# Attention, the routed network's light end and its heavy start: operations reordered, score written directly, batch 1's row choice moved

### What is the reference?

```python
x = x + attention(layernorm(x))          # 8 batches, 512 tokens, 256 channels, 32 heads, ReLU linear attention
x = x + routed_ffn(layernorm(x))
x = x + hawk(layernorm(x))               # gated linear recurrence
x = x + routed_ffn(layernorm(x))         # the same network again

def routed_ffn(x):
    light_out = ffn(x, gamma_light, ...)                       # 128 hidden units, every token
    s = einsum('bnd,d->bn', x, routing_token)
    b = -relu(s)
    for _ in range(50):
        a = EPS * log(8) - EPS * logsumexp((s + b) / EPS)
        b = -relu(s + a)
    scores, idx = top_k(exp((s + a + b) / EPS), 256)           # 256 of a batch's 512 tokens
    routed_out = ffn(x[idx], gamma_heavy, ...)                 # 1024 hidden units
    return light_out + zeros.at[idx].set(routed_out)
```

### Which lines change?

In attention TensorE transposes the normalised batch b+2 before it projects batch b, with a wait that keeps the transpose banks free, and VectorE splits b+2 before it adds the residual of b. Scores are accumulated straight into `g.score`, without a copy. In the light block the routing exponentials are worked in place in PSUM. At its end ScalarE takes the logarithm and the last exponential before the split of batch 7 and the gelu of batch 6; TensorE makes the keys' transposes, then batch 7's up product, then spreads batch 0's ranks, and last makes both down products. The ranks, row numbers and gather of batch 1 move from the light block to the start of the heavy block.

```diff
@@ attention_phase, TensorE @@
         def _(pe):
             def turn(n, src, ready, done):
                 pe.wait_ge(ready, T * (n + 1))
+                if src is w.xn and not (isinstance(n, int) and n < 2):
+                    pe.wait_ge(s.a_pilo, KC * (n - 1))
                 for k in range(KC):
                     for t in range(T):
                         mm = nc.tensor.transpose(tp[k][:, t * P:(t + 1) * P], src[:, t, k * P:(k + 1) * P], g.ident[:, :])
@@ -338,9 +340,9 @@
                 turn(b, w.pi, s.a_pi, s.a_tpi)
                 if more:
                     keys_values(b + 1, range(1, T))
-                project(b)
                 if far:
                     turn(b + 2, w.xn, s.a_xn, s.a_tp)
+                project(b)
 
             pe.wait_ge(ws.c_id, 5)
             turn(0, w.xn, s.a_xn, s.a_tp)
@@ -509,9 +511,9 @@
                 split_pi(b)
                 if prev:
                     ffn_moments(nc, v, b - 1, g, w.xp, s.a_ffn)
-                residual(b)
                 if far:
                     split_x(b + 2)
+                residual(b)
 
             nc.vector.memset(w.kv[:, :, :, P:], 1.0).then_inc(s.a_ones, 1)
             v.wait_ge(ws.ld_x0, 16)
@@ -659,9 +661,7 @@
     for t in range(T):
         v.wait_ge(step, base + 2 * T + 1 + t)
         nc.vector.scalar_tensor_tensor(xp[:, :], xs[t], u.mv[:, t, 0:1], g.token[:, :], ALU.subtract, ALU.mult,
-                                       accum_out=u.s4[:, t:t + 1]).then_inc(step, 1)
-    v.wait_ge(step, base + 3 * T + 1)
-    nc.vector.tensor_copy(g.score[:, cols], u.s4[:, :]).then_inc(step, 1)
+                                       accum_out=g.score[:, bass.ds(b * T + t, 1)]).then_inc(step, 1)
     wait_apart(v, g.loaded, step, base + FFN_STEPS)
 
 
@@ -762,7 +762,7 @@
     with ExitStack() as ctx:
         w = tensors(ctx, nc, f"l{f}_",
                     gf=([P, PAIR, N], F32), gh=([P, PAIR, N], F32R), gl=([P, PAIR, N], F32R), yt_h=([P, KC, N], F32R), yt_l=([P, KC, N], F32R),
-                    row=([B, N], F32), kth=([B, 1], F32), u=([B, 2], F32), u0=([B, 1], F32), parts=([B, PARTS], F32), lu=([B, PARTS], F32), log=([B, 1], F32),
+                    row=([B, N], F32), kth=([B, 1], F32), u=([B, 2], F32), u0=([B, 1], F32), parts=([B, PARTS], F32), lu=([B, PARTS], F32),
                     A=([B, 1], F32), top=([B, 1], F32), minus=([P, P], F32R))
         yt_h, yt_l = [[part[:, :].rearrange("p (k n) -> p k n", k=KC), spare[:, :, :]] for part, spare in ((kept.rows_h, w.yt_h), (kept.rows_l, w.yt_l))]
         junk = kept.ind[0:B, :]
@@ -774,6 +774,7 @@
         hid = banks(ctx, nc, f"l_hid{f}", 1)[0]
         rank_rows = banks(ctx, nc, f"l_exp{f}", 1)[0]
         exps = rank_rows[0:B, :]
+        log = exps[:, 0:1]
         out = banks(ctx, nc, f"l_out{f}", 2)
         st, kc, bc = out[0], rank_rows, rank_rows
         n0 = B * f
@@ -847,8 +848,7 @@
                     down(b - 2, b % PAIR)
                 if b + 1 < B:
                     turn(b + 1, (b + 1) % PAIR)
-                up(b, b % PAIR)
-            down(B - 2, 0)
+                    up(b, b % PAIR)
             pe.wait_ge(r.r_step, base + STEPS)
             for t in range(T):
                 mm = nc.tensor.transpose(kc[:, t * B:(t + 1) * B], kept.key[:, t * P:(t + 1) * P], g.ident[0:B, 0:B])
@@ -857,9 +857,10 @@
             for t in range(T):
                 mm = nc.tensor.transpose(bc[:, t * P:(t + 1) * P], kept.col[:, 0, t:t + 1].broadcast_to([P, P]), g.ident[:, :])
             mm.then_inc(r.r_first, 1)
+            up(B - 1, 1)
+            spread_ranks(nc, pe, f, 0, rank_rows, s, g, kept)
+            down(B - 2, 0)
             down(B - 1, 1)
-            spread_ranks(nc, pe, f, 0, rank_rows, s, g, kept)
-            spread_ranks(nc, pe, f, 1, rank_rows, s, g, kept)
 
         @block.sync
         def _(sp):
@@ -903,7 +904,7 @@
 
             def exponents(i):
                 act.wait_ge(r.r_step, before_window(i) + 1)
-                nc.scalar.activation(exps, d[:, :], ACT.Exp, scale=1.0 / EPS_ROUTE).then_inc(r.r_exp, 1)
+                nc.scalar.activation(exps, exps, ACT.Exp, scale=1.0 / EPS_ROUTE).then_inc(r.r_exp, 1)
 
             def logarithm(i):
                 act.wait_ge(r.r_step, before_window(i) + 1 + STEPS_IN + PARTS)
@@ -921,20 +922,22 @@
             last.then_inc(s.f_y, 1)
             for b in range(B):
                 hi_y(b, b % PAIR)
-                if b > 0:
+                if 0 < b < B - 1:
                     gelu(b - 1, (b - 1) % PAIR)
                 if b == WINDOW_END:
                     logarithm(0)
                     exponents(1)
+                if b == B - 1:
+                    logarithm(WINDOWS - 1)
+                    act.wait_ge(r.r_step, base + STEPS - 3)
+                    nc.scalar.activation(exps, d[:, :], ACT.Exp, scale=1.0 / EPS_ROUTE).then_inc(r.r_exp, 1)
                 lo_y(b, b % PAIR)
                 if b >= PAIR:
                     take(b - 2)
-            logarithm(WINDOWS - 1)
-            act.wait_ge(r.r_step, base + STEPS - 3)
-            nc.scalar.activation(exps, d[:, :], ACT.Exp, scale=1.0 / EPS_ROUTE).then_inc(r.r_exp, 1)
             act.wait_ge(r.r_kt, f + 1)
             nc.scalar.activation(kept.col[:, :, :].rearrange("p b t -> p t b"), kc[:, 0:B * T].rearrange("p (t b) -> p t b", t=T),
                                  ACT.Copy).then_inc(r.r_kcol, 1)
+            gelu(B - 2, 0)
             gelu(B - 1, 1)
             take(B - 2)
             take(B - 1)
@@ -944,7 +947,7 @@
             def window(i):
 
                 n = before_window(i)
-                nc.vector.tensor_scalar(d[:, :], w.row[:, :], w.top[:, 0:1], CAP * EPS_ROUTE, ALU.subtract, ALU.min).then_inc(r.r_step, 1)
+                nc.vector.tensor_scalar(exps, w.row[:, :], w.top[:, 0:1], CAP * EPS_ROUTE, ALU.subtract, ALU.min).then_inc(r.r_step, 1)
                 if i == 0:
                     ffn_scales(nc, v, f, 1, g, scale, r.r_scale, r.r_root)
                 v.wait_ge(r.r_exp, (WINDOWS + 1) * f + i + 1)
@@ -961,9 +964,9 @@
                 nc.vector.tensor_scalar(w.parts[:, 2:3], u, FAR, 1.0, ALU.mult, ALU.min).then_inc(r.r_step, 1)
                 n = n + PARTS
                 v.wait_ge(r.r_ln, WINDOWS * f + i + 1)
-                nc.vector.reduce_sum(w.log[:, :], w.lu[:, :], AX.X).then_inc(r.r_step, 1)
+                nc.vector.reduce_sum(log, w.lu[:, :], AX.X).then_inc(r.r_step, 1)
                 v.wait_ge(r.r_step, n + 1)
-                nc.vector.scalar_tensor_tensor(w.A[:, :], w.log[:, :], EPS_ROUTE, w.top[:, :], ALU.mult, ALU.add).then_inc(r.r_step, 1)
+                nc.vector.scalar_tensor_tensor(w.A[:, :], log, EPS_ROUTE, w.top[:, :], ALU.mult, ALU.add).then_inc(r.r_step, 1)
                 v.wait_ge(r.r_step, n + 2)
                 nc.vector.tensor_scalar(w.top[:, :], w.A[:, :], -LOG_U0 * EPS_ROUTE, None, ALU.add).then_inc(r.r_step, 1)
                 v.wait_ge(r.r_step, n + 3)
@@ -1003,11 +1006,6 @@
             coefficients(nc, v, f, 0, s, kept)
             v.wait_ge(r.r_const, CONSTS * (f + 1))
             chosen_rows(nc, v, f, 0, 0, rank_rows, s, kept)
-            v.wait_ge(r.r_next, 16 * (f + 1))
-            for t in range(T):
-                rank(nc, v, f, 1, t, kept.keys[:, 1, :], s, g, kept)
-            coefficients(nc, v, f, 1, s, kept)
-            chosen_rows(nc, v, f, 1, 1, rank_rows, s, kept)
 
         @block.gpsimd
         def _(pool):
@@ -1061,7 +1059,6 @@
             pool.wait_ge(s.f_ys0, 16 * PAIRS * (f + 1))
             pool.wait_ge(s.f_ys1, 16 * PAIRS * (f + 1))
             gather_rows(nc, pool, f, 0, 0, token_rows, s, kept)
-            gather_rows(nc, pool, f, 1, 1, token_rows, s, kept)
 
 
 def rank(nc, v, f, b, t, keys, s, g, kept):
@@ -1218,6 +1215,7 @@
                 down(b, par, 1)
 
             turn(0, 0)
+            spread_ranks(nc, pe, f, 1, rank_rows, s, g, kept)
             steps(body)(pe)
             down(B - 1, 1, 2)
             down(B - 1, 1, 3)
@@ -1321,7 +1319,11 @@
                 if prev2:
                     moments(b - 2)
 
+            v.wait_ge(r.r_next, 16 * (f + 1))
+            ranks(1, range(T))
+            coefficients(nc, v, f, 1, s, kept)
             lo_gathered(0, 0)
+            chosen_rows(nc, v, f, 1, 1, rank_rows, s, kept)
             v.wait_ge(r.r_all, 16 * (B - 2) * (f + 1))
             steps(body)(v)
             combine(B - 2)
@@ -1360,6 +1362,7 @@
                     gather_rows(nc, pool, f, b + 2, par, token_rows, s, kept)
                 join(b)
 
+            gather_rows(nc, pool, f, 1, 1, token_rows, s, kept)
             steps(body)(pool)
             if hawk_ln is not None:
                 pool.wait_ge(s.b_x, T)
```

More of the change, by code:

```diff
@@ L45 @@
 ROW_STEPS = 2 * T + 1
-FFN_STEPS = 3 * T + 2
+FFN_STEPS = 3 * T + 1
 HALF_STEPS = 6
@@ L165, in build @@
         ln_a = tensors(ctx, nc, "ln_a_", **moments, nb=([P, T], F32))
```

(2 more changed lines are left out.)

### What did one profiled run look like?

How to read it: one execution, slowest core, us unless ns; L and a number is a source line. 1 busy time by engine, 2 the same in 40 slices (tenths; PEclk the granted TensorE clock), 3 DMA queues, 4 the chain that set the end, 5 groups by cost and what they waited for, 6 DMA issues and landing times. The chain is left out here.

```text
span 866.0 us, 13219 instructions
## 1 busy us (share of the span) xinstructions
PE 681.3 (79%) x4168; PEld 604.3 (70%) x4168; DVE 645.8 (75%) x1552; ACT 472.6 (55%) x868; POOL 360.8 (42%) x287
## 2 busy tenths in 40 slices
PE   3999888938854999955989999998934794599992
PEld 2788777826744999954768777786733684499992
DVE  5568998588943598874549999999978885457843
ACT  4434333228852555532677898887552794255560
POOL 4832442029611545533154346533333951055442
PEclk9999999968886999996998999999975887699997
DMA  9101000003220112111000000000000312013334
GB/s 344 71 18 55 0 0 0 1 0 122 74 86 25 62 62 85 67 56 36 1 0 2 1 2 0 0 0 1 1 0 1 137 59 92 19 61 116 117 122 145
DMA packets 28608, 44.17 MB, mean 51 GB/s; under 512 B 2304, under 2 KB 23296, under 8 KB 27920
## 3 DMA queue, kind: packets, MB, share of 16 engines
q1 hardware_dynamic: 25344, 35.16, 11.8%
q0 software_dynamic: 3072, 8.39, 2.9%
q10 hardware_dynamic: 144, 0.02, 0.0%
HBM read 26.76 MB, written 16.81 MB: 50 GB/s over the span
## 5 line engine op out<-in xcount | busy, mean ns | idle before, releaser
L1246 ACT ACTIVATE h_gh<-h_hid,g_vec 128x256 fp32r<-128x256 f32 x128 | 61.1, 477 | 93.4 <-PE h_hid L87 93.4
L1290 DVE TENSOR_TENSOR h_gl<-h_hid,h_gh 128x512 fp32r<-128x512 f32 x64 | 44.1, 689 | 52.2 <-ACT h_hid L1247 41.9
L954 DVE SCALAR_TENSOR_TENSOR k_ind<-l_exp,l_u,l_kth 8x512 f32<-8x512 f32 x100 | 73.9, 739 | 4.8 <-ACT l_exp L906 1.3
L87 PE MATMUL h_hid<-h_yg_h,g_w_h 128*128 128x256 f32 x256 | 75.2, 294 | 2.8 <-DVE h_yg_l L1282 2.8
L1784 POOL TENSOR_TENSOR h_si<-h_si,h_xc 128x512 f32<-128x512 f32 x21 | 34.9, 1681 | 100.3 <-ACT h_si L1582 100.3
L87 PE MATMUL h_acc<-g_w_h,h_gh 128*128 128x256 f32 x256 | 72.3, 282 | 2.1 <-DVE h_gl L1290 2.1
L87 PE MATMUL h_hid<-h_yg_h,g_w_l 128*128 128x256 f32 x256 | 73.7, 288 | 0.0
L87 PE MATMUL h_hid<-h_yg_l,g_w_h 128*128 128x256 f32 x256 | 73.6, 287 | 0.0
L87 PE MATMUL h_acc<-g_w_l,h_gh 128*128 128x256 f32 x256 | 72.1, 282 | 0.0
L87 PE MATMUL h_acc<-g_w_h,h_gl 128*128 128x256 f32 x256 | 72.1, 282 | 0.0
L1127 POOL DMA_INDIRECT k_y<-tokens,k_to_gather x32 | 35.1, 1095 | 83.2 <-DVE k_to_gather L1117 43.8
(11 more groups left out here) (327 smaller groups left out, 2358.4 us busy)
## 6 DMA issues: line engine op xcount, KB each, us to landing
tokens<-k_y SPq DMA_DIRECT2D x16, 512.0 KB, 2.8
k_keys<-tokens SPq DMA_DIRECT2D x16, 512.0 KB, 4.1
k_keys<-key_rows SPq DMA_DIRECT2D x14, 256.0 KB, 4.4
out<-g_x SPq DMA_DIRECT2D x7, 512.0 KB, 3.5
g_x<-in_x SPq DMA_DIRECT2D x2, 1536.0 KB, 12.1
raw_ff<-in_w SPq DMA_DIRECT2D x2, 1152.0 KB, 17.1
raw_ff<-in_gw SPq DMA_DIRECT2D x1, 1152.0 KB, 4.9
g_x<-in_x SPq DMA_DIRECT2D x2, 512.0 KB, 5.3
```

The costliest lines, as they stand in the source:

```text
L87: mm = nc.tensor.matmul(out, st, mv, start=first and n == 0, stop=last and n == len(flat) - 1, skip_group_check=True)
L954: nc.vector.scalar_tensor_tensor(junk, exps, u, w.kth[:, 0:1].broadcast_to([B, N]), ALU.min, ALU.mult, accum_out=w.u[:, (j + 1) % 2:(j + 1 ...
L1246: nc.scalar.activation(w.gh[:, p, u % 2, :], whole, ACT.Gelu, bias=g.b1[:, u:u + 1])
L1290: nc.vector.tensor_tensor(w.gl[:, p, :, :], hid[p][:, :].rearrange("p (u s) -> p u s", u=2), w.gh[:, p, :, :].bitcast(F32), ALU.subtract). ...
```

### What were the times without the change?

| what | value |
|---|---|
| median of 3 runs | 862.88 us (861.52 to 865.51) |
| the profiled execution's own time | 867.75 us |
| its span in the profile | 866.0 us |
| mean granted TensorE clock | 0.898 |
| TensorE busy | 681.3 us (79%) |
| VectorE busy | 645.8 us (75%) |
| ScalarE busy | 472.6 us (55%) |
| GpSimd busy | 360.8 us (42%) |
| 246 to 272 us (light end to heavy start, first network) | TensorE 7.89, VectorE 11.28, ScalarE 5.43, GpSimd 6.06 us busy; granted clock 0.62 |
| 712 to 746 us (the same in the second network) | TensorE 14.55, VectorE 14.24, ScalarE 12.12, GpSimd 6.67 us busy; granted clock 0.67 |

### What was expected?

The prediction took the light-to-heavy passage, ordered by one chain from routing row to block's end, and attention as the places of gain: 862.9 - 13 (6.5 us, twice) - 2 for attention, about 848 us, range 841 to 856.

### What happened to the run time?

New time over old: 0.9698, so faster.

The kernel took 838.86 us (median of 4 runs, 837.47 to 839.43) against 864.19 us before (median of 4, 861.52 to 869.28). The ratio is 0.9698, 95% interval 0.9649 to 0.9746: 22 to 30 us less, with 26 in the middle (25.3 by the two medians). The forecast was 848 us, 841 to 856.

The account below looks back on a forecast made before the run.

Parts of the forecast that it names:

- the chain from the logarithm over the ranks to the gathers and the block's end: Light end: routing row, logarithm and exponential, ranks, rows, gathers and block's end set when TensorE begins the heavy part.
- VectorE's wait for the logarithm: Light end: VectorE sat idle 4.10 us for the logarithm and should get it about 3.7 us sooner.
- batch 0's rows: Light end: batch 0's row choice, which waited 4.68 us for ranks, comes near 249.8 instead of 255.65.
- The light ends: End of the light part in both routed networks: net gain 6.5 us, twice, is 13.
- the start of the heavy part: After the light block's end: heavy transposes start near 259.3 instead of 269.59.
- the last "take": Light end: the last take ends near 258, before the heavy transposes near 259.3.
- batch 1's rank comparisons: Heavy start: four comparisons, 0.8 us each, precede the first product, which starts 4.3 us after the block, not 2.5.
- batch 1's late gather: Heavy part: batch 1's gather lands about 2 us too late for its transposes, leaving net 6.5 us a network.
- Attention: Attention stage: shrinking waits for the mask and the removed score copy give 2 us in all.
- waits for the normalised rows: Attention: TensorE's 10.0 us of waits for the split input become waits for the normalised input, about as long.
- waits for the masked products of VectorE: Attention: TensorE's waits for the mask, 4.5 us, should shrink; part of the 2 us.
- A small score copy goes: Attention: removal of a small score copy, without its own size, within the 2 us in all.

### Why was the prediction wrong: right way and right place, too small by 10 us?

The main cause of the gain is the end of the light part, in both networks: with the new order there and the move of batch 1's choice of rows to the heavy part alone, the kernel took 848.2 us against 865.0, 16.8 us less. The other 9 us lie outside the light ends, where the forecast had 2. There the largest single part is a copy of four numbers a partition, removed by writing the routing scores directly: that alone gave 10.1 us.

- **The direction, and what bounds the kernel there.** The forecast said that the chain from the logarithm over the ranks to the gathers and the block's end sets when the heavy part starts. That held. The first heavy product came 33.5 us after the routing steps before and 23.0 after. VectorE's wait for the logarithm fell from 4.10 to 0.27 us, close to the 3.7 us forecast, and batch 0's rows were chosen 11.1 us after the routing steps, where the forecast had 11.2 and it was 17.1 before.
- **The light ends: 6.5 us each was forecast, 13 in all; 16.8 was measured.** The mis-sized term is the start of the heavy part, put 10.3 us earlier. Counted from the end of the routing steps it came 12.0 us earlier (31.0 to 19.0 us). The step that failed is the last copy of light outputs out of PSUM by ScalarE (the last "take"), forecast near 258 us: that time fits two down products run wholly at the low clock. Before the change batch 6's down product ran at 0.28 us a matmul; then TensorE waited, last 3.28 us for the low part of batch 7's gelu, and made batch 7's down product at 0.41 us a matmul but for the first, until 254.39 us. After it, the up product, the ranks and both down products follow without a gap from 239.51 us on, and from 244.96 us the matmuls take 0.28. These are bias matmuls of the two down products after the change:

```profile
244.56 0.41 PE L833 MATMUL l_tp<-g_b2l,g_ones 128*128 128x256 f32 x1
...
245.20 0.28 PE L833 MATMUL l_tp<-g_b2l,g_ones 128*128 128x256 f32 x1
...
247.55 0.28 PE L833 MATMUL l_tp<-g_b2l,g_ones 128*128 128x256 f32 x1
```

  The last take ended at 248.95 us, 16.6 us after the routing steps, where the forecast had 19.4 (258 less 238.6). By the two paces in these rows, 0.21 and 0.12 us from start to start, the 23 matmuls at the higher clock make about 2.2 of these 2.8 us, an estimate. Of the 2.8 us 1.1 were lost again: TensorE restarted 2.4 us after the last take, where the forecast had 1.3. The granted clock of the whole stretch from the keys' transposes to the first heavy product, whose levels are 1.2 and 2.4 GHz, was 0.62 before and 0.73 after. The Trainium skill, TensorE: Matmul & The Clock Gate, "Part 1: The HAM clock gate", describes a clock that falls with an idle engine and rises with sustained work; by that rule, the trace agrees (0.41 us a matmul behind the wait of 3.28 us, 0.28 in the gapless run).
- **What is given back.** The forecast took 1.8 us from each network for batch 1's rank comparisons ahead of the first heavy product, and 2 for batch 1's late gather. The first cost 1.4: the 12.0 us at the start of the heavy part were 10.6 at the first product. The gather was late, by 2.73 us for TensorE in the first network and 2.51 in the second:

```profile
262.60 1.11 PE L1170 MATMUL h_yg<-g_ident,k_y 128*128 128x128 f32 x4 [2.73 <-DMA k_y<-tokens,k_to_gather]
```

  Of the 10.6 us 8.5 were left at batch 2's ranks, a loss of 2.1. This term was right.
- **Attention: 2 us forecast for its new order and the copy together.** With the new order alone (a batch transposed before the projection, split before the residual) the kernel took 862.6 us against 865.0, 2.4 less and within the noise. TensorE's 10.0 us of waits for the low part of the split input became 10.0 us of waits for the normalised rows, as forecast, and its waits for the masked products of VectorE, 4.5 us before, were 3.6 with the whole change.
- **"A small score copy goes" is the step that failed outright.** It had no size of its own in the forecast, only a share of the 2 us. With the scores written directly and nothing else changed the kernel took 855.3 us against 865.4, 10.1 less (6.7 to 13.1 by the interval). The copy is busy 0.17 us undisturbed, but in attention it took 2.07 to 2.36 us in five cycles and ended each time with an addition of GpSimd; the split that TensorE waits for stood behind it. Its waits for the split fell from 10.0 to 3.0 us. The forecast read the wait of TensorE and did not ask what VectorE had done just before. No run kept the copy and took GpSimd's addition away from it.
- **The exponentials and the logarithm's sum in PSUM had no term in the sum.** Alone they took the kernel from 865.4 to 860.7 us, 4.7 less (1.6 to 6.1 by the interval); 3.1 of it are seen in the light parts, where two operations that GpSimd had held went from 1.38 and 1.27 us to 0.14 and 0.74.
- **The parts do not simply add up.** By their medians they make 16.8 + 2.4 + 10.1 + 4.7 = 34 us alone, by their ratios 32; together they gave 25 or 26. The intervals are wide enough that the times do not settle this. The profiles point at attention: the direct scores alone reached the score transposes at 178.8 us and the whole change at 184.8. There TensorE stands 10.0 us in six cycles for normalised rows, where 3.0 us of waits for the split were left, and in two of the cycles the mask's scaling is held by GpSimd for 2 us. So the new order seems to cost once the copy is gone. This rests on one profile of each; the whole change without attention's order was not run.
- **What stays open.** The gated recurrence between the networks took 273.1 to 273.8 us in five kernels, 271.8 with the direct scores alone, 271.9 with the exponentials in PSUM alone and 269.0 with the whole change. The copy stood in it too, six times at 0.17 us and not held, four times with a wait of up to 0.29 us behind it, which fits the 1.3 to 2.0 us that the direct scores gave. No line of the PSUM change lies in that stage. What differs with it is the granted clock in the third thirty microseconds, before (first row, 0.89) and with the PSUM change alone (second row, 1.00). Columns: stretch, its length, TensorE, weight loads, VectorE, ScalarE, GpSimd, clock, DMA share, GB/s.

```profile
451.30:481.30 30.00, 25.45 (x115) 20.62 (x114) 28.96 (x43) 21.83 (x35) 15.21 (x11) 0.89 0.00 1
449.25:479.25 30.00, 25.51 (x130) 21.25 (x131) 28.84 (x44) 23.99 (x37) 15.49 (x10) 1.00 0.00 1
```

  With the direct scores alone it was 0.89 as before, with the whole change 0.94. Why the clock differs, and how much of the gain it makes, is not shown.

### What carries over to other kernels?

Where TensorE waits for an operation of VectorE, look at the operation ahead of that one, and compare its duration with its shortest in the same group: a tiny copy that takes 2.3 us is a stall in disguise, and it can be worth more than a reordering around it (10.1 us against 2.4 here). A reordering made around such a stall should be measured again once the stall is gone. Where several engines meet at a block's end, put the start of the longest chain across engines ahead of work that nothing waits for; and where that work then follows without gaps, do not price it at the low clock that the gaps had caused.

### What did the runs show of the hardware that was not expected?

- A VectorE operation that reads and writes only SBUF can be held until a running GpSimd operation ends: a copy of 4 elements a partition took 2.29 us instead of 0.17, ending within 0.03 us of GpSimd's. A scaled addition of one element a partition took 1.38 us with its operands in SBUF and 0.14 with one of them in PSUM, both beside a busy GpSimd. The Trainium skill, SBUF — State Buffer, section "SBUF: two separate sides", states an exclusive lock on a port pair that VectorE and GpSimd share, taken by VectorE's two-port modes and, against a GpSimd operation that reads SBUF, by its operations with two SBUF inputs; by that rule, the traces agree.
- The scaling of attention's mask, 16 elements a partition, is held too, 2.20 to 2.86 us for its two operations in three cycles before and up to 2.11 after, against 0.38 undisturbed, although its scalar comes from PSUM; the tensor operand and the output lie in SBUF.
- Five kernels with attention as it was before ran its stage in 186.0 to 191.2 us, and the runs of one kernel spread over 8 us (860.10 to 868.12). With the whole change attention's cycles of 20.2 and 20.1 us are those in which the mask's scaling took 2.11 and 1.97 us, and those of 18.7 and 18.6 us have it at 0.38. In the kernel before, a cycle of 20.3 us has it at 0.37, so it is not all that decides.
